# Context means' products moved to the lead-in, weight casts in four parts over two steps, bulk loads reordered

**Profiler page.** How to read it: one execution, slowest core, us unless ns; L and a number is a source line. 1 busy time by engine, 2 the same in 40 slices (tenths; PEclk the granted TensorE clock), 3 DMA queues, 4 the chain that set the end, 5 groups by cost and what they waited for, 6 DMA issues and landing times.

```text
span 803.7 us, 14805 instructions
## 1 busy us (share of the span) xinstructions
PE 699.5 (87%) x5653; PEld 410.2 (51%) x5653; DVE 557.6 (69%) x1192; ACT 448.6 (56%) x801; POOL 305.4 (38%) x232
## 2 busy tenths in 40 slices
PE   3478888888877768999999999899999897899996
PEld 2133343334432224766766666666666464566664
DVE  4888889787799827644699469847948764565545
ACT  2146888777776757754765675656454423243331
POOL 3001655654430014554486449444734312122220
PEclk9857789776799998999999999999999999999999
DMA  4632334223322013001000000100000000000000
GB/s 138 202 97 80 85 97 127 84 78 98 100 66 57 6 53 112 2 1 47 1 1 23 25 1 2 46 1 2 2 1 1 1 27 0 1 27 1 27 1 27
DMA packets 38926, 35.12 MB, mean 44 GB/s; under 512 B 6180, under 2 KB 34376, under 8 KB 38728
## 3 DMA queue, kind: packets, MB, share of 16 engines
q1 hardware_dynamic: 38856, 34.17, 14.2%
HBM read 25.49 MB, written 8.68 MB: 43 GB/s over the span
## 4 chain that ended last, share of the span: by engine, by line
PE 44%; DVE 13%; ACT 3%; issue 3%; POOL 0%; DVEq 0%; ACTq 0%; POOLq 0%
PE ps_o L1157 12%; PE ps_h L1138 11%; PE ps_h L1199 7%; PE ps_o L1213 2%; PE ps_turn L1199 2%; PE ps_o L1240 2%; PE ps_turn L1225 2%; DVE act_h L1569 2%; PE ps_side L1172 1%; DVE w L1695 1%; ACT w L1406 1%; DVE mix_stats L1581 1%; PE ps_turn L1232 1%; DVE gate_rows L1557 1%; DVE y L1607 1%
## 5 line engine op out<-in xcount | busy, mean ns | idle before, releaser
L665 DVE TENSOR_REDUCE neg_max<-scores 128x2 f32<-128x512 f32 x256 | 162.5, 681 | 17.7 <-PE scores L343 15.9
L548 ACT ACTIVATE probs<-scores_t 128x512 f32<-128x512 f32 x256 | 139.2, 599 | 58.3 <-PE scores_t L359 56.0
L1827 POOL TENSOR_TENSOR hidden<-act_h,hidden 128x512 f16<-128x512 f32 (+1 forms) x100 | 119.9, 1200 | 128.0 <-ACT hidden L1373 127.7
L1157 PE MATMUL ps_o<-w,hidden 128*128 128x256 f16 x1056 | 131.6, 273 | 0.0
L1138 PE MATMUL ps_h<-x_t,w 128*128 128x512 f16 x528 | 128.3, 379 | 0.0
L1569 DVE TENSOR_TENSOR act_h<-act_h,gates 128x512 f32<-128x512 f32 x88 | 71.8, 816 | 73.4 <-ACT act_h L1362 71.5
L1157 PEld LDWEIGHTS ps_o<-w,hidden 128*128 128x128 f16 x1056 | 103.2, 98 | 24.8
L1362 ACT ACTIVATE act_h<-ps_h,b 128x512 f32<-128x512 f32 x88 | 60.7, 690 | 86.5 <-PE ps_h L1138 85.8
L389 PE MATMUL sums<-probs,v_wide 128*32 128x256 f32 x1024 | 91.4, 448 | 8.4 <-ACT probs L548 8.2
L1833 POOL TENSOR_TENSOR hidden<-act_h,hidden 128x512 f16<-128x512 f32 x32 | 38.3, 1198 | 143.6 <-ACT hidden L1394 143.6
L343 PE MATMUL scores<-stack 25*128 25x256 f16 x512 | 59.4, 316 | 36.4 <-DVE neg_max L665 26.2
(11 more groups left out here) (209 smaller groups left out, 1094.9 us busy)
## 6 DMA issues: line engine op xcount, KB each, us to landing
parts_room<-part SPq DMA_DIRECT2D x48, 128.0 KB, 2.0
stack<-parts_room SPq DMA_DIRECT2D x64, 96.0 KB
stage<-in_L_ffn_routed_w_dram SPq DMA_DIRECT2D x8, 704.0 KB, 4.4
x<-in_x_dram SPq DMA_DIRECT2D x4, 512.0 KB, 7.6
context<-in_ctx_dram SPq DMA_DIRECT2D x4, 512.0 KB, 7.6
summary<-summary_room SPq DMA_DIRECT2D x1, 2048.0 KB, 7.4
out_dram<-x SPq DMA_DIRECT2D x8, 256.0 KB, 2.2
stage<-in_L_ffn_gate_w_dram SPq DMA_DIRECT2D x4, 256.0 KB, 3.2
```

The lines of the kernel that those rows point to most:

```text
L548: act.activation(probs[:, (4 * n + g) % 3, r], scores_t[:, (16 * n + u) % 3, :].rearrange("p (s t) -> p s t", s=ST), ACT.Exp, scale=HD ** ...
L665: dve.tensor_reduce(neg_max[:, n % 2, at:at + ST], scores[:, score_bank(n, u), :].rearrange("p (s t) -> p s t", s=ST), AX.X, ALU.max, nega ...
L1157: mm = pe.matmul(ps_o[:, q // 2, q % 2, :], hidden[0:rows, n % BUFS, a, q * P:(q + 1) * P], rhs, start=(i == 0 and k == 0 and q % 2 == 0), ...
L1827: pool.tensor_tensor(hidden[0:rows, n % BUFS, 1], act_h[0:rows, n % BUFS], hidden[0:rows, n % BUFS, 0], ALU.subtract).then_inc(s["h_low"], 1)
```

**Starting point.**

| what | value |
|---|---|
| median of 3 runs | 802.85 us (802.84 to 806.43) |
| the profiled execution's own time | 805.46 us |
| its span | 803.7 us |
| TensorE matmuls busy | 699.5 us (87%) |
| VectorE busy | 557.6 us (69%) |
| ScalarE busy | 448.6 us (56%) |
| GpSimd busy | 305.4 us (38%) |
| moved by DMA | 35.12 MB, mean 44 GB/s |

**Reference program.**

```python
x = x + _L0_xattn_ref(_layernorm(x), ctx, mask, mask, Wq, bq, Wk, bk, Wv, bv)   # 16 heads of 8, softmax
x = x + _L0_ffn_ref(_layernorm(x), ...)      # 2 shared and 16 routed experts, top 4
x = x + _L1_xattn_ref(_layernorm(x), ctx, decay, W_in, b_in, W_out, b_out, gamma, beta)
x = x + _L1_ffn_ref(_layernorm(x), ...)

# inside _L1_xattn_ref
K = sigmoid(decay)
xk = einsum('btd,ed->bte', kv, W_in) + b_in
s = K * s + xt                               # scan over t
proj = einsum('btd,ed->bte', states, W_out) + b_out
summary = mean(proj, axis=1)                 # so a weighted sum of kv over t, then W_in and W_out
```

**Modification.** The 32 mean products leave slot 5 of steps 0 to 7. They go to the lead-in: six batches at once in slot 2 of step -3, then one batch in each of ten slots up to slot 3 of step -1. They are written into the PSUM bank of the value sums (`sums`) in place of `ps_shared`, and one copy on ScalarE in slot 5 of step -1 takes the place of VectorE's eight. The first value product waits for that copy. `mean_weights`, VectorE's chain that makes the weight column, moves from the end of step -3 to before step -4. The table's transposes move one slot later, in the other order of halves. Weight pieces are cast in four parts, in slots 6 and 7 of one step and 0 and 1 of the next, in place of three parts in slots 5 to 7. On the DMA queue the table rows and centroids are now issued after the third context chunk, ahead of the fourth, and both x chunks come last.

```diff
-PIECE_PARTS = 3
-PART_SLOTS = (5, 6, 7)
-MEAN_STEPS = NB // 2
+PIECE_PARTS = 4
+PART_SLOTS = (6, 7, 0, 1)
...
-        two_means = shared[:, 1, 0:2 * C].rearrange("p (c e) -> p c e", c=C)
+        mean_slots = {(-3, 2): range(0, 6), (-2, 0): [6], (-2, 1): [7], (-2, 3): [8], (-2, 4): [9], (-2, 5): [10],
+                      (-2, 6): [11], (-2, 7): [12], (-1, 0): [13], (-1, 1): [14], (-1, 3): [15]}
...
-                    for c in (2, 3):
-                        context_chunk(c)
-                        x_chunk(c)
+                    context_chunk(2)
+                    sp.dma_start(rows[:, 0:TABLE_K], dram["L1_ffn_down_embed"].rearrange("(k p) d -> p k d", p=P)).then_inc(s["rows_in"], 16)
+                    sp.dma_start(rows[0:EXPERTS, TABLE_K], dram["L0_ffn_centroids"]).then_inc(s["rows_in"], 16)
+                    context_chunk(3)
+                    x_chunk(2)
+                    x_chunk(3)
...
                     if g == 0 and n > 0:
                         pe.wait_ge(s["sums_evac"], n)
+                    elif g == 0:
+                        pe.wait_ge(s["mean_t"], 1)
...
-                mean_products(n - 1)
+                mean_projections(n - 1)
...
-                if 0 <= k < MEAN_STEPS:
-                    if k == 0:
-                        pe.wait_ge(s["weight"], 2)
-                    for e in range(2):
-                        b = 2 * k + e
-                        pe.wait_ge(s[f"ctx_in{b // CHUNK_B}"], 16)
-                        for c in range(C):
-                            pe.matmul(two_means[:, c, e:e + 1], context[:, b, c * P:(c + 1) * P], weight[:], start=True, stop=True)
...
+            def context_means(batches):
+                for b in batches:
+                    pe.wait_ge(s[f"ctx_in{b // CHUNK_B}"], 16)
+                    if b == 0:
+                        pe.wait_ge(s["weight"], 2)
+                    for c in range(C):
+                        mm = pe.matmul(all_sums[:, c * NB + b:c * NB + b + 1], context[:, b, c * P:(c + 1) * P], weight[:], start=True, stop=True)
+                    if b == LAST:
+                        mm.then_inc(s["mean_mm"], 1)
...
+                context_means(mean_slots.get((k, j), []))
...
-                if k == -1 and j < C:
-                    if j == 0:
+                if k == -1 and j in (1, 2):
+                    if j == 1:
                         pe.wait_ge(s["rows_in"], 32)
...
-                else:
+                elif at < len(cuts):
...
+                if k == -1 and j == 5:
+                    act.wait_ge(s["mean_mm"], 1)
+                    act.activation(mean_t[:].rearrange("p c b -> p (c b)"), all_sums[:, 0:C * NB], ACT.Copy).then_inc(s["mean_t"], 1)
...
-                    if j in PART_SLOTS and 1 <= k <= PIECES:
-                        weights_high(k - 1, PART_SLOTS.index(j))
+                    if j in PART_SLOTS:
+                        at = PART_SLOTS.index(j)
+                        i = k - 1 - at // 2
+                        if 0 <= i < PIECES:
+                            weights_high(i, at)
...
-                if 0 <= k < MEAN_STEPS:
-                    dve.tensor_copy(mean_t[:, :, 2 * k:2 * k + 2], two_means).then_inc(s["mean_t"], 1)
...
-                if k == -3 and j == 7:
-                    mean_weights()
...
             take_stats(0)
             take_shift(0)
+            dve.wait_ge(s["decay_in"], 16)
+            mean_weights()
```

More of the change, by code:

```diff
@@ L166, in front_phase @@
                   "stats", "moments", "base", "rstd", "shift", "xn",
-                  "proj_turned", "proj_cols", "table_turned", "table_high", "table_low", "mean_t", "summary", "summary_out",
+                  "proj_turned", "proj_cols", "table_turned", "table_high", "table_low", "mean_mm", "mean_t", "summary", "summary_out",
                   "qk_mm", "part_high", "part_low", "parts_out", "stack_in", "score_mm", "max_done", "max_turned", "max_cut", "max_out", "max_in",
@@ L180, in front_phase @@
         all_sums = sums[:].rearrange("p g t -> p (g t)")
-        two_means = shared[:, 1, 0:2 * C].rearrange("p (c e) -> p c e", c=C)
+        mean_slots = {(-3, 2): range(0, 6), (-2, 0): [6], (-2, 1): [7], (-2, 3): [8], (-2, 4): [9], (-2, 5): [10],
+                      (-2, 6): [11], (-2, 7): [12], (-1, 0): [13], (-1, 1): [14], (-1, 3): [15]}
         turned_c = scores_t[:, 1, 0:C * EXPERTS].rearrange("p (c e) -> p c e", c=C)
-        table_cuts = [(scores_t[:, 2], [w["table_down"][:, a, 0] for a in range(2)]),
+        table_cuts = [(scores_t[:, 0], [w["table_down"][:, a, 1] for a in range(2)]),
                       (turned_c, [w["centroids"][:, a] for a in range(2)]),
-                      (scores_t[:, 0], [w["table_down"][:, a, 1] for a in range(2)])]
+                      (scores_t[:, 2], [w["table_down"][:, a, 0] for a in range(2)])]
         cells = flat.rearrange("p (n x) -> p n x", x=16)
@@ L297, in step @@
                         sp.dma_start(biases[:, i, :], dram[name].rearrange("(o d) -> o d", o=1)).then_inc(s["proj_bias_in"], 16)
-                    sp.dma_start(rows[:, 0:TABLE_K], dram["L1_ffn_down_embed"].rearrange("(k p) d -> p k d", p=P)).then_inc(s["rows_in"], 16)
-                    sp.dma_start(rows[0:EXPERTS, TABLE_K], dram["L0_ffn_centroids"]).then_inc(s["rows_in"], 16)
                 if k == SUMMARY_STEP + 2:
@@ L407, in value_rows, with mean_projections @@
                 mm.then_inc(s["v_mm"], 1)
-            def mean_products(k):
-                if 0 <= k < MEAN_STEPS:
-                    if k == 0:
-                        pe.wait_ge(s["weight"], 2)
-                    for e in range(2):
-                        b = 2 * k + e
-                        pe.wait_ge(s[f"ctx_in{b // CHUNK_B}"], 16)
-                        for c in range(C):
-                            pe.matmul(two_means[:, c, e:e + 1], context[:, b, c * P:(c + 1) * P], weight[:], start=True, stop=True)
+            def mean_projections(k):
                 if k == MIDDLE_STEP:
-                    pe.wait_ge(s["mean_t"], MEAN_STEPS)
+                    pe.wait_ge(s["mean_t"], 1)
                     pe.wait_ge(s["proj_bias_in"], 32)
@@ L428, in mean_products @@
                 if k == SUMMARY_STEP:
-                    pe.wait_ge(s["mean_t"], MEAN_STEPS + 1)
+                    pe.wait_ge(s["mean_t"], 2)
                     for c in range(C):
@@ L466, in late @@
                     for kk in range(TABLE_K):
-                        mm = pe.transpose(table_cuts[2 * j][0][:, kk * P:(kk + 1) * P], rows[:, kk, j::C], t["ident"][:])
+                        mm = pe.transpose(table_cuts[2 * j - 2][0][:, kk * P:(kk + 1) * P], rows[:, kk, 2 - j::C], t["ident"][:])
                     mm.then_inc(s["table_turned"], 1)
-                    if j == 0:
+                    if j == 1:
                         for c in range(C):
@@ L576, in late @@
                     act.activation(proj_cols[:, i].rearrange("p c d -> p (c d)"), scores_t[:, i], ACT.Copy).then_inc(s["proj_cols"], 1)
-                if k == -1 and j in (0, 1):
-                    for i, (src, dst) in list(enumerate(table_cuts))[2 * j:2 * j + 2]:
+                if k == -1 and j == 5:
+                    act.wait_ge(s["mean_mm"], 1)
+                    act.activation(mean_t[:].rearrange("p c b -> p (c b)"), all_sums[:, 0:C * NB], ACT.Copy).then_inc(s["mean_t"], 1)
+                if k == -1 and j in (1, 2):
+                    for i, (src, dst) in list(enumerate(table_cuts))[2 * j - 2:2 * j]:
                         act.wait_ge(s["table_turned"], i + 1)
@@ L733, in late @@
                     take_shift(3)
-                if k == -1 and j in (1, 2):
-                    for i, (src, dst) in list(enumerate(table_cuts))[2 * j - 2:2 * j]:
+                if k == -1 and j in (2, 3):
+                    for i, (src, dst) in list(enumerate(table_cuts))[2 * j - 4:2 * j - 2]:
                         dve.wait_ge(s["table_high"], i + 1)
```

**Effect.** New time over old: 0.9922, so faster.

The changed kernel takes 797.19 us against 803.76 us (medians of 20 runs each); the ratio is 0.9922, 95% interval 0.9904 to 0.9940. The profiled execution took 799.15 us with a span of 797.4 us.

A forecast was written before the change was run, and what follows sets the result against it. TensorE and VectorE were taken to pace each other in the attention steps. Terms -8 (products), +1 -1 -1 (lead-in), -2 +4 (casts) sum to -7 us, so about 796 us, range 788 to 802.5.

The forecast's parts named there:

- Removing the products from slot 5 is worth 8 us by itself: Steps 0 to 7: about 11 us less TensorE time, some gap turning into other waits, counted as 8 us gained.
- The new cast slots cost 4 us and give 2: Attention steps: casts no longer delaying the sums' evacuation give 2 us; ScalarE waiting on three first-weight pieces costs 4.
- The lead-in nets 1 us of gain: two gains of 1 us, a loss of 1: Lead-in: 16 product batches lose 1 us; earlier first reduction and no table-row wait gain 1 us each.
- The first reduction: Lead-in: weighting chain (4.1 us) moves into VectorE's idle 3.93 us, so this no longer starts behind it, 1 us gained.
- The wait of 1.62 us for the table rows: Lead-in: this wait should go, counted as 1 us gained.
- The strongest way to the other side, that GpSimd's loop sets the step: Casts, subtraction and scaling grow by a slot; low clock stays through a fuller lead-in: 808 us; slower given 0.06.

**Why the prediction was right in its total and wrong in how the gain was made.**

The forecast was 796 us in a range of 788 to 802.5; 797.19 us was measured, a ratio of 0.9922 (0.9904 to 0.9940).

**The main cause.** The two parts of the change gain their time together: the products leave slot 5, and the casts leave the place ahead of the copy of the sums. With the products and the loads moved and the casts in their old slots the ratio was 0.9994 (0.9971 to 1.0017). With the casts moved and the products in place it was 0.9976 (0.9944 to 1.0008). With both it is 0.9922, and the eight steps between VectorE's first and ninth reciprocal went from 131.9 to 122.8 us in the profiled executions. The new order of the loads went with the products in every run, so its share is not known. That the total came out within 2 us of the forecast is luck in part, as two misses cancelled: 8 us were credited to the products and a cost of 2 us to the casts, where the products moved first gave nothing that shows and the casts on top of them about 6 us (taken the other way round, about 2 us for the casts and 4 for the products).

- *Removing the products from slot 5 is worth 8 us by itself.* This step failed. Moved without the casts, the products gave nothing that the medians show, and 4.5 us of the eight steps in one profiled execution (127.4 against 131.9 us). The rest reappeared one slot on: TensorE's waits for ScalarE's copy of the sums grew from 1.8 to 14.4 us, since that copy stood behind a 1.23 us cast, which itself waited about 2 us for GpSimd's 7.56 us scaling. Without those four scalings the same kernel took 793.89 us (ratio 0.9881) and the wait was 5.5 us; the kernel before was not run without them, so this ties the wait to the scalings and does not price the products. That the products were on the path was right; that a queue stood right behind them was missed.
- *The new cast slots cost 4 us and give 2.* This step failed in sign. Given the moved products, the new slots are worth 0.9994 - 0.9922, 0.7% or about 6 us. The cost that was forecast is real: ScalarE waits 8.0 us for GpSimd, 3.7 before, and 2.35 to 2.59 us on each of three pieces where 1.5 was forecast. With the casts alone moved, TensorE's waits for the copy (4.7 and 1.8 us before) went, as forecast. With both moved, ScalarE waits for GpSimd after it has copied the sums and not before, so TensorE is held by the exponentials behind that wait (6.8 us in four waits of up to 3.1).
- *The lead-in nets 1 us of gain: two gains of 1 us, a loss of 1.* The loss was sized right and the gains did not come. The first pair of scores that needs the reloaded maxima started at 51.70 us with the products and at 50.68 without them, so they cost 1.0 us; before the change it started at 49.70. The first reduction came 0.26 us earlier, not 1. The wait of 1.62 us for the table rows went, but TensorE then waited 2.31 us for VectorE's copy of the turned table. So up to this pair the lead-in lost 2.0 us. By VectorE's first reciprocal the changed kernel was 0.5 us ahead (71.71 against 72.24 us), with the products of step 0 gone from its way (1.05 us) and a granted clock of 0.81 instead of 0.50 from 40 to 60 us; another kernel with the same lead-in had it at 73.20, so no gain is shown.
- *The strongest way to the other side, that GpSimd's loop sets the step, was half true.* The loop is 30.9 us for two steps in the changed kernel with no idle time but its waits for the casts, and the eight steps ran at its pace, 15.3 us each. That is no loss, since steps took 16.5 us before. That the loop is what holds them there is not shown: without four of its scalings, and with the casts in their old slots, the steps still took 15.1 us.
- *Steps 8 to 12 were left out of the sum.* They took 73.6 us, 70.8 before, in the profiled executions; the granted clock from 220 to 240 us was 0.83 against 0.94. The kernel with increments in place of the products took 72.9 us there with a clock of 1.00 in that window, so the clock of that window alone does not account for it. The cause stays open.

The changed kernel with the products left out altogether was slower than with them: 803.62 us (1.0004). In the profiled executions most of that lies at one event late in the phase. With 128 records fewer in TensorE's stream an instruction fetch fell beside the store of the last maxima to DRAM, which took 2.77 us in place of 1.41. TensorE waited 2.2 us, its granted clock fell to the lower level (1.2 GHz), and two steps took 26.1 us in place of 19.2. Increments that restore the stream's length brought back 1.42 us, 19.2 us and 797.24 us. The fetch began 0.3 us behind the store's issue in the slow case and 1.9 to 4.3 us ahead of it in the others, and its packet took about as long (1.15 us in one trace, worked out from its share of the DMA engines) as the store was late; that the two shared a DMA engine is not shown. The Trainium skill, "Runtime: NRT & Kernel Launch", section "Instruction fetch mechanics", says that the sequencer fetches its instructions through a DMA queue of its own in blocks of 16 KiB, mostly hidden. The trace agrees with the block (0.02 MB in one packet of q8) and not with hidden: about 7 us went where this one fell, the 1.4 us by which the store was late and the clock that fell with it. The Trainium skill, "TensorE: Matmul & The Clock Gate", section "What's actually happening", has the clock follow how busy TensorE has been, half rate being the idle state; the trace agrees, with a clock of 1.00 ahead of the 2.2 us wait and 0.50 within 5 us of it.

**What to carry to other kernels.**

Before pricing work taken out of one slot, read what the freed engine waits for next and what stands ahead of that on the other engine's queue: here a copy of 0.6 us behind a cast that waited for a third engine swallowed the gain in the medians. Put what releases the critical engine first in its queue and optional work, such as casts, behind it. When a kernel with work left out is slower, look for a moved instruction fetch or a fallen clock before drawing a conclusion, and keep the stream's length when leaving work out. What fills the gap is not free either: the increments moved a point of the lead-in by 1.9 us.

**What the runs showed of the hardware that was not expected.**

An instruction fetch of 16 KB beside a 16 KB store coincided in two kernels with a store of 2.70 and 2.77 us, where 1.41 to 1.43 us was usual at that place. A wait of TensorE of 2.2 us instead of 0.8 to 1.1 us there was followed by 15 us at the lower clock, and two steps took some 7 us more: a delay of 1.4 us grew fivefold. Adding 128 semaphore increments to TensorE's stream moved the fetch 2.6 us ahead of the store, and the late store was gone.
